# Projection and attention in one stage, the first maximum blocks among the last five chunks, ScalarE's units written out

### What is the reference?

```python
q = proj(Wq, bq) / math.sqrt(hd)      # 1x1 convolutions, 8 heads of 32 channels, 4096 positions
k = proj(Wk, bk)
v = proj(Wv, bv)
attn = jax.nn.softmax(jnp.einsum('bnd,bmd->bnm', q, k), axis=-1)
fuse = jnp.einsum('bnm,bmd->bnd', attn, v)
hybrid = _conv1x1(jnp.concatenate([x, fuse], axis=1), Wf, bf)
x = hybrid * m + x * (1.0 - m)        # m: the upsampled mask
# second layer: depthwise 3x3, gate, 1x1, depthwise 3x3, 1x1, times its input
```

### Which lines change?

The projection and the attention become one stage. Projection's buffers now lie in tiles of attention: x, `full` and `v1` in the upper half of `prob`, `high` and `low` in `kk[1]`, its PSUM banks in `st` and `acc` (two for q and k instead of four). The transposed weights lie in the lower half of `prob`. The 16 chunks are written out in six pieces each; behind each piece of the last five chunks come three or four of the 96 first maximum blocks. ScalarE's loop over units is written out. The row of ones of `kk[1]` comes by DMA from `kk[0]`.

```diff
-GROUPS = [4, 4, 4, 4, 4, 4]
-BY_VECTOR = []
+STEPS = B * NCH
+STORES = 6
+PIECES = ("q0", "q1", "v0", "k0", "k1", "v1")
+GROUPS = [4, 4, 4, 4, 4, 4]
...
+FIRST_BLOCKS = MAXMM + BLOCKS_AHEAD
+BLOCK_CHUNKS = 5
+PLAIN_CHUNKS = STEPS - BLOCK_CHUNKS
+
+def blocks_at(n, i):
+    if n < PLAIN_CHUNKS:
+        return range(0)
+    slots = BLOCK_CHUNKS * len(PIECES)
+    at = (n - PLAIN_CHUNKS) * len(PIECES) + i
+    return range(FIRST_BLOCKS * at // slots, FIRST_BLOCKS * (at + 1) // slots)
...
 # sync
+            for n in range(STEPS):
+                if n + 2 < STEPS:
+                    sp.wait_ge(x_used, n + 1)
+                    load_x(n + 2, n % 2)
+                if n == STEPS - 1:
+                    row(0, 0)
+                    load_q(2, 0, qm, qm_loaded)
+                put_projected(n, n % 2)
+                if n == PLAIN_CHUNKS - 2:
+                    for p in range(2):
+                        sp.wait_ge(qk_stored[p], 16 * STORES * (1 + NCH // 2))
+                        sp.wait_ge(v_stored[p], 16 * (1 + NCH // 2))
+                    load_q(0, 0, qm, qm_loaded)
+                    load_kv(0, 0, 0, parts=1, first=first_keys)
...
+                if n == PLAIN_CHUNKS:
+                    load_q(0, 0, qq, q_loaded)
+                    load_q(1, 1, qm, qm_loaded)
+                    load_q(1, 1, qq, q_loaded)
...
 # tensor
+            def project(n, p, i):
+                piece, j = PIECES[i][0], int(PIECES[i][1])
...
+                else:
+                    k = j if piece == "q" else 2 + j
+                    w = keep["wq" if piece == "q" else "wk"]
+                    pe.wait_ge(full_ready, 4 * n + k + 3)
+                    for kt in range(CT):
+                        mm = nc.tensor.matmul(pq[k % 2][:, :], w[:, kt, j * P:(j + 1) * P], x[p][:, kt, :],
+                                              start=(kt == 0), stop=(kt == CT - 1))
+                    mm.then_inc(qk_ready, 1)
...
-            for j in range(MAXMM):
-                if j == MAXMM // 2:
-                    pe.wait_ge(kv_loaded[0], KV_INC)
-                max_block(0, 0, 0, j, first=True)
-            pe.wait_ge(qm_loaded[1], Q_INC)
-            for j in range(BLOCKS_AHEAD):
-                max_block(1, 1, 0, j)
+            for n in range(STEPS):
+                for i in range(len(PIECES)):
+                    project(n, n % 2, i)
+                    for j in blocks_at(n, i):
...
+                        max_block(j // MAXMM, j // MAXMM, 0, j % MAXMM, first=j < MAXMM)
...
 # scalar
-            for n in range(HN + TAIL_FIRST):
-                sum_tail(n // HN, n // HN, n % HN, first=n < HN)
-            unit(0, 0, prev=False)
-            with act.Fori(0, UNITS // 2 - 2) as u2:
-                unit(u2 * 2 + 1, 1)
-                unit(u2 * 2 + 2, 0)
-            unit(UNITS - 3, 1)
-            unit(UNITS - 2, 0, ahead=1)
-            unit(UNITS - 1, 1, ahead=0)
+            for n in range(STEPS):
+                for i, piece in enumerate(PIECES):
+                    if piece[0] != "v":
+                        take_projected(n, n % 2, 2 * "qk".index(piece[0]) + int(piece[1]))
+                    for j in blocks_at(n, i):
+                        if j % MB == MB - 1:
+                            sum_tail(j // MAXMM, j // MAXMM, j % MAXMM // MB, first=j < MAXMM)
+            act.wait_ge(put_away, 16 * len(IMAGE_WEIGHTS))
+            act.wait_ge(low_ready, 4 * (STEPS + 2))
+            for p in range(2):
+                act.wait_ge(v_stored[p], 16 * (1 + STEPS // 2))
+            for u in range(UNITS):
+                unit(u, u % 2, prev=u > 0, ahead=min(2, UNITS - 1 - u))
```

More of the change, by code:

```diff
@@ L214, in upsample @@
     link(nc.vector.tensor_copy(rows[:, 31, 1, :], m64[:, 31, :]))
[L217 to L359, removed]
-            with pool.Fori(0, STEPS // 2) as i2:
-                for p in range(2):
-                    n = i2 * 2 + p
-                    pool.wait_ge(qk_stored[p], 16 * STORES * (i2 + 1))
-                    for k in range(4):
-                        pool.wait_ge(high_ready, 4 * n + k + 1)
-                        nc.gpsimd.tensor_tensor(low[p][:, k, :], full[p][:, k, :], high[p][:, k, :].bitcast(F32),
-                                                ALU.subtract).then_inc(low_ready, 1)
@@ L408, in chain_order @@
 def chain_order():
-    chains = [k for k, size in enumerate(GROUPS) if k not in BY_VECTOR and size > 1]
+    chains = [k for k, size in enumerate(GROUPS) if size > 1]
     order = [(k, i) for k in chains for i in range(1, GROUPS[k])]
@@ L419, with main_phase @@
 CHAINS = chain_order()
-PIECES = [(k, h, half) for k in BY_VECTOR for h in range(2) for half in range(2)]
-ADDS = {False: len(CHAINS), True: len(PIECES)}
+ADDS = len(CHAINS)
+FIRST_BLOCKS = MAXMM + BLOCKS_AHEAD
[7 more added lines that the diff above has]
+    return range(FIRST_BLOCKS * at // slots, FIRST_BLOCKS * (at + 1) // slots)
 def adds_until(k, i):
-    if k in BY_VECTOR:
-        return 4 * BY_VECTOR.index(k) + 4
     return CHAINS.index((k, i)) + 1
-def attention_phase(nc, keep, scratch):
+def main_phase(nc, dram, keep, scratch, prob):
     with ExitStack() as ctx:
@@ L440, in attention_phase @@
         sem = lambda name: ctx.enter_context(nc.semaphore(name))
-        kk = [sb(f"keys{p}", [SPLIT + 1, 2, N], F32R) for p in range(2)]
+        kk = [sb(f"keys{p}", [P, 2, N], F32R) for p in range(2)]
         vv = [sb(f"values{p}", [P, 2, MT, HD]) for p in range(2)]
@@ L444, in attention_phase @@
         qm = [sb(f"max_queries{p}", [SPLIT, 2, CH], F32R) for p in range(2)]
-        prob = sb("prob", [P, RING, 2, CH])
+        as_parts = lambda a: a.rearrange("p (k n) -> p k n", n=CH)
+        spare = kk[1][:, :, :].rearrange("p h n -> p (h n)")
+        high = [as_parts(spare[:, 4 * CH * p:4 * CH * (p + 1)]) for p in range(2)]
+        low = [as_parts(spare[:, 4 * CH * (2 + p):4 * CH * (3 + p)]) for p in range(2)]
+        spare = prob[:, RING // 2:RING, :, :].rearrange("p r h n -> p (r h n)")
+        x = [as_parts(spare[:, 2 * CH * p:2 * CH * (p + 1)]) for p in range(2)]
+        full = [as_parts(spare[:, 4 * CH * (1 + p):4 * CH * (2 + p)]) for p in range(2)]
+        v1 = [spare[:, 2 * CH * (6 + p):2 * CH * (7 + p)].rearrange("p (h m d) -> p h m d", h=HEADS, m=NSUB)
+              for p in range(2)]
         psum = [sb(f"prob_sum{r}", [P, 2, CH]) for r in range(len(GROUPS))]
@@ L462, in attention_phase @@
         acc = ctx.enter_context(nc.psum_tensor("acc", [P, CH], F32))
+        pq = [st[0], st[1]]
+        pv = [t[:, :].rearrange("p (s c) -> p s c", s=2) for t in (st[2], acc)]
+        x_loaded = [sem(f"x_loaded{p}") for p in range(2)]
+        x_used = sem("x_used")
+        qk_ready = sem("qk_projected")
+        v_ready = sem("v_projected")
+        full_ready = sem("full_ready")
+        high_ready = sem("high_ready")
+        low_ready = sem("low_ready")
+        v_copied = sem("v_copied")
+        put_away = sem("image_weights_stored")
+        qk_stored = [sem(f"qk_stored{p}") for p in range(2)]
+        v_stored = [sem(f"v_stored{p}") for p in range(2)]
         kv_loaded = [sem(f"kv_loaded{p}") for p in range(2)]
@@ L469, in attention_phase @@
         ones_row = sem("row_of_ones_ready")
+        ones_copied = sem("row_of_ones_copied")
         scores = sem("scores_ready")
         exp_done = sem("exp_done")
-        added = {False: sem("added_by_gpsimd"), True: sem("added_by_vector")}
+        added = sem("added")
         v_done = sem("v_products_done")
@@ L515, in add, with load_x, put_projected @@
             nc.gpsimd.tensor_tensor(psum[k][:, :, :], a, prob[:, (first + i) % RING, :, :],
-                                    ALU.add).then_inc(added[False], 1)
-        def add_up(dve, u, k, h, half):
-            first, last = GROUP_END[k] - GROUPS[k], GROUP_END[k] - 1
-            dve.wait_ge(sums_done, SUMS * u + k // 2 + 1)
-            dve.wait_ge(exp_done, TILES * (u + 1) + 2 * last + h + 1)
-            cols = slice(half * CH // 2, (half + 1) * CH // 2)
-            tiles = prob[:, first % RING:last % RING + 1, h, cols].rearrange("p t n -> p n t")
-            nc.vector.tensor_reduce(psum[k][:, h, cols], tiles, AX.X, ALU.add).then_inc(added[True], 1)
+                                    ALU.add).then_inc(added, 1)
+        x_rows = dram["x"].rearrange("b (t p) h w -> p (b t) (h w)", p=P)
+        q_rows = scratch["q"].rearrange("(t h c) s r n -> h s r t c n", h=2, c=NCH)
+        k_rows = scratch["k"].rearrange("(t s r) n -> s r t n", s=2, r=P)
         @block.sync
         def _(sp):
+            for p in range(2):
+                sp.sem_inc(qk_stored[p], 16 * STORES)
+                sp.sem_inc(v_stored[p], 16)
+            def load_x(n, p):
+                b, c = n // NCH, n % NCH
+                sp.dma_start(x[p], x_rows[:, b * CT:(b + 1) * CT, c * CH:(c + 1) * CH]).then_inc(x_loaded[p], 16)
+            def put_projected(n, p):
+                b, c = n // NCH, n % NCH
```

(164 more changed lines are left out.)

9 lines of the change are left out of this document (4 added, 5 removed).

### Where does the old version spend its time?

The page is one execution under the profiler, slowest core; times in us unless marked ns, Lnnn a source line. Parts: engine busy times, 40 slices in busy tenths (PEclk is TensorE's granted clock), DMA queues, the critical chain, the costliest instruction groups (busy, mean ns, idle before and its releaser), DMA issues. The chain is left out here.

```text
span 4378.9 us, 80623 instructions
## 1 busy us (share of the span) xinstructions
PE 3920.1 (90%) x19317; PEld 2054.6 (47%) x19317; DVE 3055.1 (70%) x5030; ACT 2937.0 (67%) x5512; POOL 2964.1 (68%) x1360
## 2 busy tenths in 40 slices
PE   7869999999989999999899989999999999969887
PEld 4535444444444444444454445544444444524333
DVE  3257777777767777777677767777777777727989
ACT  1228777777777777777677777777777777850313
POOL 3427778778878778887687788777777777870000
PEclk9959999999999999999899999999999999989999
DMA  6932211221112112211121112211221111112021
GB/s 208 286 69 38 39 20 21 40 38 18 19 28 40 30 20 30 40 30 21 31 40 30 21 18 37 37 20 20 40 39 20 21 21 20 16 48 82 19 77 39
DMA packets 298174, 189.55 MB, mean 43 GB/s; under 512 B 199186, under 2 KB 223940, under 8 KB 297668
## 3 DMA queue, kind: packets, MB, share of 16 engines
q1 hardware_dynamic: 297860, 186.20, 21.5%
HBM read 124.32 MB, written 61.47 MB: 42 GB/s over the span
## 5 line engine op out<-in xcount | busy, mean ns | idle before, releaser
L875 DVE TENSOR_REDUCE block_max<-mx 128x1 f32<-128x512 f32 (+1 forms) x3584 | 2527.0, 761 | 1000.4 <-PE mx L676 982.2
L816 ACT ACTIVATE prob<-st 128x512 f32<-128x512 f32 x4096 | 2134.0, 606 | 736.4 <-PE st L665 506.1
L665 PE MATMUL st<-queries,keys 97*128 97x512 f32 x4096 | 1637.1, 421 | 238.6 <-ACT prob L816 203.4
L515 POOL TENSOR_TENSOR prob_sum<-prob_sum,prob 128x1024 f32<-128x1024 f32 x768 | 1823.5, 2390 | 20.3 <-POOL prob_sum L515 18.6
L676 PE MATMUL mx<-keys,max_queries 96*128 96x512 f32 x4096 | 1611.1, 420 | 86.3 <-ACT tail_exp L806 51.1
L515 POOL TENSOR_TENSOR prob_sum<-prob 128x1024 f32<-128x1024 f32 x384 | 915.3, 2384 | 765.1 <-PE acc L708 690.2
L665 PEld LDWEIGHTS st<-queries,keys 97*128 97x128 f32 x4096 | 789.5, 194 | 822.4 <-ACT prob L816 381.7
L676 PEld LDWEIGHTS mx<-keys,max_queries 96*128 96x128 f32 x4096 | 810.5, 198 | 464.2 <-ACT tail_exp L806 205.9
L688 PE MATMUL acc<-prob,values 128*32 128x512 f32 x8192 | 1025.4, 620 | 0.0
L806 ACT ACTIVATE tail_exp<-mx,negated_max 128x1024 f32<-128x1024 f32 x512 | 574.0, 1121 | 106.7 <-DVE negated_max L879 87.5
L688 PEld LDWEIGHTS acc<-prob,values 128*32 128x32 f32 x8192 | 219.3, 112 | 503.1 <-ACT prob L816 254.7
(11 more groups left out here) (106 smaller groups left out, 1279.8 us busy)
## 6 DMA issues: line engine op xcount, KB each, us to landing
max_queries<-q_scratch SPq DMA_DIRECT2D x384, 64.0 KB
queries<-q_scratch SPq DMA_DIRECT2D x384, 64.0 KB
keys<-k_scratch SPq DMA_DIRECT2D x168, 128.0 KB, 5.2
x<-in_x SPq DMA_DIRECT2D x18, 512.0 KB, 3.7
q_scratch<-high SPq DMA_DIRECT2D x32, 256.0 KB, 4.5
k_scratch<-high SPq DMA_DIRECT2D x16, 512.0 KB, 4.9
q_scratch<-low SPq DMA_DIRECT2D x32, 256.0 KB, 4.9
k_scratch<-low SPq DMA_DIRECT2D x16, 512.0 KB, 4.7
```

The costliest lines, as they stand in the source:

```text
L515: nc.gpsimd.tensor_tensor(psum[k][:, :, :], a, prob[:, (first + i) % RING, :, :], ALU.add).then_inc(added[False], 1)
L665: nc.tensor.matmul(st[bank(i, p)][:, :], kk[gp][:, h, s * P:(s + 1) * P], qq[p][:, h, :], start=True, stop=True).then_inc(scores, 1)
L816: nc.scalar.activation(prob[:, s % RING, h, :], st[bank(i, p)][:, :], ACT.Exp).then_inc(exp_done, 1)
L875: nc.vector.tensor_reduce(bmax[p][:, hn, k:k + 1], banks.rearrange("p b n -> p (b n)"), AX.X, ALU.max, negate=True).then_inc(mx_taken, 1)
```

### What were the times without the change?

| | |
|---|---|
| median of 3 runs | 4376.66 us (4370.67 to 4379.8) |
| the profiled execution: time, span | 4380.74 us, 4378.9 us |
| TensorE, VectorE, ScalarE, GpSimd busy | 90%, 70%, 67%, 68% |
| maximum block, TensorE, mean | 420 ns, 4096 of them |
| exponential, ScalarE, 128x512, mean | 606 ns, 4096 of them |
| maximum, VectorE, mean | 761 ns, 3584 of them |
| mean granted TensorE clock | 0.933 |

### Faster or slower?

Run time went down by 8.2%.

The changed kernel takes 4016.28 us (median of 4 runs, 4009.41 to 4018.49) against 4375.24 us before (4370.67 to 4379.8); the ratio is 0.9177, with a 95% interval of 0.9161 to 0.9193, so 359 us are gone.

A forecast was written before the change was run, and what follows sets the result against it. In attention TensorE is nearly always busy, but stands still with ScalarE's loop; it also loses time between projection and attention. 4377 - 320 - 40 = 4017 us; predicted 4015 us, between 3970 and 4110.

The forecast's parts named there:

- the gaps of ScalarE's loop: Attention: 31 ScalarE waits, with TensorE idle and then at lower clock, 11 us each, 340 us; 320 us claimed after taking off 20.
- the spread blocks: End of projection: 96 first maximum blocks, spread over five chunks at full clock, cost TensorE 40 us, perhaps 47 with waits.
- the units at the end of the kernel before: After 3740 us, ScalarE's already written-out units show no such gap and take 51 us each, against 56.3 us over attention.
- The seam between projection and attention: From last projection to first score, about 97 us before, was to become 57 us: 40 us saved.
- the last stores: End of projection: about 10 us remain for the stores that ScalarE awaits before unit 0.
- The two terms: Savings of 320 us in attention, from ScalarE's loop, and of 40 us between projection and attention.
- The strongest rival: Attention: 64 written-out units each miss their instruction loads, 64 stops of 11 us, 4700 us; chance of slower 0.05.

### Why the prediction held: the gaps of ScalarE's loop

The main cause of the measured 359 us is that ScalarE no longer jumps back in its loop over units, and so no longer waits for instructions. The kernel before with ScalarE's units written out, and nothing else changed, took 4074.43 us against 4379.05 us, 305 us less; the joining of projection and attention and the spread blocks gave the other 58 us on top.

- The forecast priced a gap at 11 us: 8.3 us in which TensorE stood still and about 3 us for some 6 us at the lower clock after it. It counted 31 of them, took off 20 us and arrived at 320 us. Writing out alone gave 305 us, 10.5 us for each of the 29 jumps back. Counted in the traces, every second unit took 61 us before and takes 51 us now. The mechanism held; the count was slightly off, and what the forecast took for one gap is two stops, 2.2 us at the jump and 6.8 us a little later (medians): 31 is 29 of the later ones and two of the earlier ones that were unusually long.
- What bore it out ahead of the runs was the length of the units at the end of the kernel before, which were written out already: 51 us each. The units of the changed kernel take 50.5 us (median). These late units carried the forecast: they showed the same work without the loop, in the same trace.
- The seam between projection and attention was put at 40 us: 97 us from the last projection to the first score, less 47 us for the spread blocks and 10 us for the last stores. The first exponential comes 30 us earlier, and with a loop whose long stops lie in the old place the joined kernel was 0.75%, 33 us, faster. By these the term was too large by 7 to 10 us. The last stores cost about what was said (TensorE waits 11.6 us), but the last projection ends 56 us later than before (268.0 against 211.6 us), not 47: the first of the spread blocks waits 11 us for keys, whose load is issued only at 157 us, when TensorE is at that block already; the sum had no term for it.
- That the sum, 4017 us, came within 1 us of the measured time is luck. The two terms miss in opposite directions: writing out alone gave 305 us and not 320, the rest 58 us and not 40. In the traces of the two kernels it is the other way round, attention is 341 us shorter and the seam 30. What lies between is attention, which was 31 us longer in the kernel with two stages and written-out units than in the joined one; the forecast had no term for that.
- The strongest rival was that written-out units would miss their instructions too, once each, 4700 us. They never do: none of the waits on "issue" that are left inside them is longer than 0.5 us in the changed kernel, and 0.7 us in the one with two stages; under any name ScalarE's longest idle time in the changed kernel's units is 4.6 us. The traces show the two side by side: 4800 exponentials, tails and copies of the written-out units without such a stop, against two stops after each jump back of a 420-instruction loop, with an instruction packet that starts 0.9 to 1.4 us after every jump.
- What the forecast did not have is that the price of a jump depends on where the loop's code lies. It took the gaps to be a property of the loop. With the loop put back in the joined kernel the time was 4136.58 us, only 120 us above the written-out one. There the loop's code begins 104 instructions later than before; with 23 idle instructions ahead of it, the stops of 6.2 to 9.2 us came back and the ratio to the kernel before rose from 0.9447 to 0.9925. In the kernel before, 14 idle instructions ahead of the loop took 2.9% off. So the two parts of the change do not add: joining first would have given 242 us and writing out then 120 us, but of the 242 us about 209 us are the new place of the loop's code (0.9925 less 0.9447, times 4379 us). The forecast split of 320 and 40 us is near the measured one only for the loop at its old place; the total does not depend on it, as no loop is left.
- The rival cause that the loop's register instructions slow every unit fell: with four units a pass in the joined kernel the added time halved, from 120 us to 64 us.

What stays open: why the place matters in just this way. The later stop falls at a border after some 11 to 14 or 35 instructions of the new pass, that is at instructions 196 to 199 and 323 or 324 of ScalarE's program, some 128 apart. It ends at about the same time after the jump, however much ScalarE has done by then: 11.8 us (median, 10.3 to 14.2) in the kernel before, and 12.4 us (11.2 to 14.8) in the joined kernel with the loop moved 23 places; with 35 instructions ahead of the border most of that time was work, and the later stop was at most 2.4 us in every pass. Why the instructions come so late was not tested. And with the loop's top moved to just behind such a border the stop was expected to shrink to 2 or 3 us, and it did so only in every fourth pass; in 22 of 29 it was 5.9 to 9.7 us at the jump. Nor was it tested why single units of the kernel with two stages and written-out units are up to 10 us longer, which makes its attention 31 us longer than the joined kernel's.

### What carries over to other kernels?

Where one engine's loop shows a wait that ends on nothing, at the same instruction of every pass, look at the jump back and at the packets of the instruction queue: compare with the same work outside the loop in the same trace, and write the loop out if the engine feeds the one that bounds the kernel. While such a loop stands, an edit ahead of it in that engine's program moves its code, and here that alone changed the time by several per cent: 5.1% up for 23 idle instructions in the joined kernel, 2.9% down for 14 in the kernel before; so judge other changes with the loop written out, or compare the gaps before believing the time. Such a stop can stand in the profile under another name: here the one at the jump was put down to TensorE on ScalarE, and to a DMA on VectorE. What it costs depends on the slack: 9.0 us of stops on ScalarE cost 10.5 us a jump, as TensorE stood still with it and came back at a granted clock of 0.50, and 14 stops of 3 us on VectorE, which waits for TensorE for 617.7 us anyway, did not show in the time (4016.55 us against 4016.28 us).

### What did the runs show of the hardware?

- The jump back of a 420-instruction loop on ScalarE stopped it twice: for 2.0 to 2.5 us at the jump in 26 of 29 passes, and for 5.2 to 7.9 us some 11 to 14 instructions later, with the DMA engines 16% busy (5.2 us) as with 85% (7.9 us). In two other places of the program the same loop cost 4.1 us a pass (stops of 2.6 to 2.9 us at the jump in 27 of 29 passes, 8.8 and 10.2 us in the other two, and at most 2.4 us later) or stopped ScalarE at the jump alone, for 5.9 to 9.7 us in 22 of 29 passes.
- The instruction queue shows it: 219 packets with the loop, 101 with its units written out, 4 more for each of the 29 jumps. They are of 8.2 KB (1.79 MB in 219); behind the jump at 461.2 us one came 1.1 us after it and the next 9.8 us later. The places of the later stop, instructions 196 to 199 and 323 or 324 of ScalarE's program, lie some 128 instructions apart.
- On VectorE a loop of 530 instructions was fetched again (87 packets for 14 jumps) and stopped VectorE for 2.9 to 3.2 us at each jump; with a loop of 266 instructions it waited 0.45 us there. The kernel took the same time, 4016.55 us against 4016.28 us, as VectorE has slack: it waits for TensorE for 617.7 us.
